# A graph attention and gated recurrent kernel: new orders of work on four engines, and a new prologue

## The edit

Prologue: x of batch 0 comes in two halves and its layer norm goes by halves; the weights are issued by ACT's queue; the row of e_j on all partitions is made by a product of a matrix of ones with diagonal matrices of e_j, without DRAM; six of the probT evictions' lower halves go to DVE; `h_tiles` and `norm1` of batch 1 and the edge tiles have new places. Body: `rstd1`, `norm1`, `dots` and `h_tiles` (now two halves) of b + 2 are moved earlier; POOL has `split_h(b + 1, 0, 0)` after the last `z_times_h`; ACT has `hnb_half(b, 2, 1)` ahead of `n_gate(b, 2, 0)`; DVE has `norm2` of the second half behind `n_input` and `new_h(b, 2, 0)` ahead of `n_input(b, 2, 1)`; PE has the first `neighbours` of the next batch between the two last `h_back`. Counts of semaphores and some places of tiles are changed to match, and are left out here.

```diff
+            for c in range(2):
+                sp.dma_start(x_nat[0][:, c * TH:(c + 1) * TH, :], x_v[0][:, c * TH:(c + 1) * TH, :]).then_inc(x0_loaded[c], 16)
+            for t in range(2):
+                sp.dma_start(adj_in[t][:], adj_v[0, t]).then_inc(adj_loaded[t], 16)
+            for c in range(2):
+                sp.wait_ge(x0_loaded[c], 16)
             sp.dma_start(x_nat[1][:], x_v[1]).then_inc(x_loaded, 16)
-            for t in range(TA):
+            for t in range(2, TA):
...
             def body(b, par, attend, prepare):
+                if prepare:
+                    rstd1(b + 2)
                 for l in range(L - 1):
                     z_times_h(b, l, 0)
                     z_times_h(b, l, 1)
                     split_h(b, l + 1, 0)
                     split_h(b, l + 1, 1)
-                    if prepare and l == 0:
-                        rstd1(b + 2)
                 if attend:
                     rstd2_half(b + 1, 0)
-                    split_h(b + 1, 0, 0)
                 z_times_h(b, L - 1, 0)
                 if attend:
                     rstd2_half(b + 1, 1)
                 z_times_h(b, L - 1, 1)
                 if attend:
+                    split_h(b + 1, 0, 0)
                     split_h(b + 1, 0, 1)
 
...
+            def load_weights():
+                for dst, src in ((w0[:], gat_w), (rows_in[0:2, :], gat_a.rearrange("(k p) o -> k (p o)", p=P)),
+                                 (rows_in[2:5, :], b_ih.rearrange("(g p) -> g p", p=P)),
+                                 (rows_in[5:8, :], b_hh.rearrange("(g p) -> g p", p=P))):
+                    act.dma_start(dst, src).then_inc(w0_loaded, 16)
+                for dst, src in ((wl_in.rearrange("p (l e) -> p l e", l=L), layer_w.rearrange("l d e -> d l e")),
+                                 (wih_in.rearrange("p (g f) -> p g f", g=3), w_ih.rearrange("(g p) f -> p g f", p=P)),
+                                 (whh_in.rearrange("p (g f) -> p g f", g=3), w_hh.rearrange("(g p) f -> p g f", p=P))):
+                    act.dma_start(dst, src).then_inc(w_loaded, 16)
+
+            def first_ej_half(c):
+                act.wait_ge(wide_ps, c + 1)
+                act.activation(ej[:, cols(c)], ps_x[c][:], ACT.Copy).then_inc(wide_done if c == 0 else row_done, 1)
+
+            def h_tiles(b, par, c):
+
+                act.wait_ge(rstd_done, c + 1 if b == 0 else ln_count(b))
                 if b > 1:
                     act.wait_ge(agg_ps, b * 2 - 2)
-                for t in range(T):
+                for t in range(c * TH, (c + 1) * TH):
                     last = act.activation(h_nat[par][:, t, :], x_nat[par][:, t, :], ACT.Relu, bias=shift[:, t:t + 1],
                                           scale=rstd[:, t:t + 1])
                 last.then_inc(h_done, 1)
...
             def first():
-                h_tiles(0, 0)
-                row_of_ej(0, 0)
+                load_weights()
+                h_tiles(0, 0, 0)
+                h_tiles(0, 0, 1)
+                first_ej_half(0)
+                first_ej_half(1)
                 leaky_tile(0, 0, 0, True)
                 for t in range(T):
                     if t + 1 < T:
                         leaky_tile(0, 0, t + 1, True)
                     if t >= 1:
-                        probT_tile(0, 0, t - 1)
+                        probT_tile(0, 0, t - 1, [0] if t >= 3 else [0, 1])
                     exp_tile(0, t)
-                    if t == 2:
-                        h_tiles(1, 1)
                     if t == TH + 2:
                         aggT_half(0, 0, 0, True)
-                probT_tile(0, 0, T - 1)
+                probT_tile(0, 0, T - 1, [0])
                 elu_exp(0, 0)
+                h0_half(0, 0, 0)
+                aggT_half(0, 0, 1, True)
...
                 if attend:
                     leaky_tile(a, a_par, 4)
+                if prepare:
+                    h_tiles(b + 2, par, 0)
+                if attend:
                     exp_tile(a, 3)
                 g_hi_half(b, 1, 0)
                 g_hi_half(b, 1, 1)
...
                 n_gate(b, 1, 0)
                 if attend:
                     leaky_tile(a, a_par, 6)
+                if prepare:
+                    h_tiles(b + 2, par, 1)
+                if attend:
                     exp_tile(a, 6)
-                if prepare:
-                    h_tiles(b + 2, par)
-                if attend:
                     aggT_half(a, a_par, 0)
                 hnb_half(b, 1, 1)
                 if attend:
...
                     h0T_half(a, a_par, 0)
...
+            def first_norm1(c):
+                dve.wait_ge(x0_loaded[c], 16)
+                for t in range(c * TH, (c + 1) * TH):
+                    last = dve.bn_stats(stats[:, t, :], x_nat[0][:, t, :])
+                last.then_inc(stats_done, 1)
+                dve.wait_ge(stats_done, c + 1)
+                for t in range(c * TH, (c + 1) * TH):
+                    last = dve.bn_aggr(mv[:, t, :], stats[:, t, :])
+                last.then_inc(mv_done, 1)
+
+            def first_dots(k, c, done):
+                dst = ej_col if k == 1 else ei[0]
+                for t in range(c * TH, (c + 1) * TH):
+                    last = dve.scalar_tensor_tensor(dot[:, k, t, :], h_nat[0][:, t, :], 1.0, w_rep[:, k, :], ALU.mult,
+                                                    ALU.mult, accum_out=dst[:, t:t + 1])
+                last.then_inc(*done)
+
+            def first_diag(c):
+
+                dve.wait_ge(first_ej, c + 1)
+                dve.wait_ge(const_done, 2)
+                col = ej_col[:, c * TH:(c + 1) * TH].rearrange("p (t o) -> p t o", o=1)
+                dve.tensor_tensor(diag[c][:], ident[:].rearrange("p (o j) -> p o j", o=1).broadcast_to([P, TH, P]),
+                                  col.broadcast_to([P, TH, P]), ALU.mult).then_inc(diag_done, 1)
+
+            def first_probT(t):
+                dve.wait_ge(probT_ps, 2 * t + 2)
+                dve.tensor_copy(probT[:, TH:T, tile_cols(t % TH)],
+                                bank_of("probT", 2 * t + 1, 0)[:].rearrange("p (j i) -> p j i", j=TH)
+                                ).then_inc(probT_dve, 1)
+
             def norm1(b, par):
...
-                norm1(0, 0)
+                first_norm1(0)
+                first_norm1(1)
                 setup_projections()
-                dots(0, 0)
-                setup_gates()
-                norm1(1, 1)
+                dve.wait_ge(setup_dve, 6)
+                dve.wait_ge(h_done, 1)
+                first_dots(1, 0, (first_ej, 1))
+                first_diag(0)
+                dve.wait_ge(h_done, 2)
+                first_dots(1, 1, (first_ej, 1))
+                first_diag(1)
+                first_dots(0, 0, (first_ej, 1))
+                first_dots(0, 1, (e_done, 2))
                 away_tile(0, 0, 0)
-                edge_tile(0, 0, 0)
                 for t in range(T):
                     scores(0, t)
+                    if t == 0:
+                        setup_gates()
+                    if t >= 3:
+                        first_probT(t - 1)
                     if t + 1 < T:
                         away_tile(0, 0, t + 1)
-                        edge_tile(0, 0, t + 1)
+                    if t < TA:
+                        edge_tile(0, 0, t)
+                    if t == TH:
+                        norm1(1, 1)
+                    if t == TH + 2:
+                        att_half(0, 0, 0, True)
+                first_probT(T - 1)
+                x1_half(0, 0, 0)
+                edge_tile(0, 0, TA)
+                edge_tile(0, 0, TA + 1)
                 setup_layer(0)
+                split_h0(0, 0, True)
+                edge_tile(0, 0, TA + 2)
+                edge_tile(0, 0, TA + 3)
+                att_half(0, 0, 1)
+                x1_half(0, 0, 1)
                 setup_layer(1)
-                att_half(0, 0, 0, True)
-                x1_half(0, 0, 0)
                 dots(1, 1)
-                att_half(0, 0, 1)
-                split_h0(0, 0, True)
-                x1_half(0, 0, 1)
+                split_h0(0, 1, True)
                 setup_layer(2)
-                split_h0(0, 1, True)
                 away_tile(1, 1, 0)
 
...
                     scores(a, 0)
                     away_tile(a, a_par, 1)
                     scores(a, 1)
+                if prepare:
+                    norm1(b + 2, par)
                 g_lo_half(b, 0, 0)
                 g_lo_half(b, 0, 1)
                 if attend:
...
                     scores(a, 3)
                     away_tile(a, a_par, 4)
                     edge_tile(a, a_par, 4)
-                if prepare:
-                    norm1(b + 2, par)
-                if attend:
                     scores(a, 4)
                 g_lo_half(b, 1, 0)
                 g_lo_half(b, 1, 1)
...
                     away_tile(a, a_par, 6)
                     edge_tile(a, a_par, 6)
                     scores(a, 6)
+                if prepare:
```

(109 more changed lines are left out.)

82 lines of the change are left out of this document (38 added, 44 removed).

## What the kernel has to compute

```python
# attention layer, on h = relu(layernorm(x))
Wh = h @ W
e = leaky_relu((Wh @ a1)[:, :, None] + (Wh @ a2)[:, None, :], 0.2)
e = where(adj > 0, e, -9e15)
x = x + elu(softmax(e, axis=2) @ Wh)
# gated recurrent layer, on h = relu(layernorm(x)), 3 steps
h_in = h
for i in range(3):
    m = h @ weight[i]
    aggr = einsum('bst,bsd->btd', adj != 0, m)
    h = gru_cell(aggr, h, w_ih, w_hh, b_ih, b_hh)   # gates r, z (sigmoid) and n (tanh)
x = x + h
```

## Where the time went without the edit

| What | Before |
|---|---|
| Median of 3 runs | 742.43 us |
| Profiled execution, its own time | 743.05 us |
| Span of the profile | 741.2 us |
| TensorE matmul busy | 644.1 us (87%) |
| VectorE busy | 533.8 us (72%) |
| ScalarE busy | 451.0 us (61%) |
| GpSimd busy | 288.5 us (39%) |
| Mean granted TensorE clock | 0.953 |
| Chain that ended last, by engine | PE 51%, DVE 21%, ACT 14%, POOL 7% |

### Its profile

The page is one execution under the profiler, slowest core; times in us unless marked ns, Lnnn a source line. Parts: engine busy times, 40 slices in busy tenths (PEclk is TensorE's granted clock), DMA queues, the critical chain, the costliest instruction groups (busy, mean ns, idle before and its releaser), DMA issues.

```text
span 741.2 us, 8817 instructions
## 1 busy us (share of the span) xinstructions
PE 644.1 (87%) x2845; PEld 474.4 (64%) x2845; DVE 533.8 (72%) x1218; ACT 451.0 (61%) x777; POOL 288.5 (39%) x295
## 2 busy tenths in 40 slices
PE   3587998979898998979889799897998979998996
PEld 2475756667575774658656586665756667666775
DVE  5768975669675795867947878567886679666444
ACT  2874866467774668556675576654857467754443
POOL 1104533335345153542623526325444335145442
PEclk9698999989999899999999899998999989999998
DMA  6421330113201231013310132012230113000101
GB/s 230 146 86 57 88 111 1 59 57 113 86 1 58 86 114 57 21 37 109 94 53 29 51 121 86 28 58 57 85 99 16 58 29 114 1 0 1 30 1 28
DMA packets 28670, 47.40 MB, mean 64 GB/s; under 512 B 1672, under 2 KB 19408, under 8 KB 28624
## 3 DMA queue, kind: packets, MB, share of 16 engines
q1 hardware_dynamic: 28624, 46.84, 19.9%
HBM read 42.60 MB, written 4.23 MB: 63 GB/s over the span
## 4 chain that ended last, share of the span: by engine, by line
PE 51%; DVE 21%; ACT 14%; POOL 7%; issue 6%; DMA 0%; DVEq 0%; POOLq 0%; ACTq 0%
PE ps_g L953 15%; PE ps_x L915 8%; PE ps_x L896 7%; ACT h_nat L350 3%; DVE hkT L724 3%; DVE nn L721 3%; DVE away L638 2%; ACT score L386 2%; DVE score L654 2%; PE ps_hn L896 2%; PE ps_x L936 2%; PE ps_r L963 2%; PE ps_r L964 2%; PE ps_r L962 2%; POOL zh L297 2%
## 5 line engine op out<-in xcount | busy, mean ns | idle before, releaser
L953 PE MATMUL ps_g<-edges,h_hi 128*128 128x512 f32 x384 | 163.1, 425 | 8.4 <-DVE h_lo L730 6.6
L953 PE MATMUL ps_g<-edges,h_lo 128*128 128x512 f32 x384 | 156.9, 409 | 0.0
L295 POOL TENSOR_SCALAR tz<-tz 128x512 f32<-128x512 f32 x48 | 29.7, 618 | 224.8 <-ACT tz L427 224.8
L386 ACT ACTIVATE score<-score,nmax 128x1024 f32<-128x1024 f32 x64 | 73.6, 1151 | 71.4 <-DVE nmax L654 71.3
L915 PE MATMUL ps_x<-probT,h_nat 128*128 128x512 f32 x224 | 99.4, 597 | 2.4 <-ACT probT L393 2.4
L953 PEld LDWEIGHTS ps_g<-edges,h_hi 128*128 128x128 f32 x384 | 77.1, 201 | 28.5 <-DVE h_lo L730 10.2
L896 PE MATMUL ps_x<-ident,score 128*128 128x128 f32 x512 | 72.6, 282 | 26.1 <-ACT aggT L401 15.1
L654 DVE CUSTOM_DVE_ANT_0 score<-score,away 128x1024 f32<-128x1024 f32 x64 | 89.2, 1394 | 7.8 <-ACT score L380 6.8
L896 PEld LDWEIGHTS ps_x<-ident,score 128*128 128x128 f32 x512 | 59.7, 145 | 42.4 <-ACT aggT L401 16.6
L953 PEld LDWEIGHTS ps_g<-edges,h_lo 128*128 128x128 f32 x384 | 76.7, 200 | 15.2
L393 ACT ACTIVATE probT<-ps_x 128x512 f32<-128x512 f32 x128 | 70.9, 596 | 13.3 <-PE ps_x L896 13.2
(11 more groups left out here) (133 smaller groups left out, 1331.6 us busy)
## 6 DMA issues: line engine op xcount, KB each, us to landing
adj_in<-in_adj SPq DMA_DIRECT2D x64, 512.0 KB, 3.3
x_nat<-in_x SPq DMA_DIRECT2D x8, 512.0 KB, 4.3
ej<-ej_kept_at SPq DMA_DIRECT2D x8, 512.0 KB, 3.6
out<-nn SPq DMA_DIRECT2D x16, 256.0 KB, 2.3
probT<-in_L_gnn_weight SPq DMA_DIRECT2D x1, 192.0 KB
probT<-in_L_gnn_w_ih SPq DMA_DIRECT2D x1, 192.0 KB
probT<-in_L_gnn_w_hh SPq DMA_DIRECT2D x1, 192.0 KB
ej_kept_at<-ej_row SPq DMA_DIRECT2D x8, 4.0 KB
```

Of the source, the lines that this page charges most:

```text
L386: act.activation(score[t % U][:], score[t % U][:], ACT.Exp, bias=nmax[:, t:t + 1], scale=-1.0, accum_out=rowsum[:, t:t + 1]).then_inc(exp_ ...
L953: last = pe.matmul(ps_g[c][:], part[:, s, :], edges[par][:, s, cols(c)], start=(s == 0 and part is h_hi), stop=(s == T - 1 and part is h_lo))
```

## A guess before measuring

TensorE was taken to bound the kernel from the second batch, busy 78.28 of 88.00 us. 742.4 - 45 (body) - 10 (prologue) = 687 us; the prediction said 689 us, range 674 to 710.

## Measured

Run time went down by 3.2%.

The changed kernel takes 718.49 us (median of 4 runs, 717.67 to 719.15), the kernel before 742.32 us beside it. The ratio is 0.9683, 95% interval 0.9657 to 0.9709: about 24 us faster, where 53 us were forecast.

A forecast was written before the change was run, and what follows sets the result against it.

The forecast's parts named there:

- the h tiles ahead of the copy: ScalarE in the body: eight h tiles, 3.17 us, no longer run right ahead of the aggT copy, whose wait is 2.5 us.
- named only as a risk: VectorE's order: early norm1 and dots wait for inputs, hold TensorE about 6 us a batch; 750 us, chance 0.04 slower.
- The first step that failed: Batch end: reordering POOL, VectorE and TensorE acts on the 4.66 us hkT wait and the 3.5 us clock loss.
- the greater part of 45: Body: 7.5 us a batch expected of 10.7 us for hkT, aggT and clock; six batches give 45 us.
- The seventh batch: Last batch: already has its neighbours early and gains nothing; its window holds 386 matmuls against 348.
- The second step that failed: Prologue: e_j without DRAM, six evictions to VectorE and h of batch 1 out of the tile loop; 10 us gained.
- the term: Prologue: ScalarE's 4.8 us wait for the spread e_j gives way to a matmul and two evictions; 10 us in all.
- the body's term: Body: 7.5 us a batch over the six batches that prepare a later one, 45 us.

## Review

### Why the prediction was right in direction and wrong in size

**The main cause of the 24 us.** The gain comes from the work that is done early for batch b + 2, not from the new end of the batch. That work is the layer norm of x (norm1 on VectorE, rstd1 on POOL), the eight h tiles on ScalarE and the dot products on VectorE. With all of it put back to its old places, and all the rest of the change kept, the kernel took 752.5 us against 718.5: these places are worth 34 us. In steps: the dots back, 718.4; the h tiles back too, 735.2 (16.8 us); norm1 and rstd1 back too, 752.5 (17.3 us). Against these 34 us stand 9.2 us that the new prologue loses. The path is that ScalarE copies aggT (the aggregated features, out of the bank that TensorE wants next) only after the h tiles, 3.2 us of work in its list, so that TensorE waits: 1.9 us with the late h tiles, 2.5 us with the late layer norm as well, which also brings back waits of 0.7 and 0.4 us for g_lo and probT. The rest is clock: with the old places the granted clock was 0.62 over the four microseconds behind the aggT wait. That the h tiles ahead of the copy were a cause was predicted and is right, at 2.8 us a batch. That the layer norm was as much of one was missed: its new place had been named only as a risk. Whether norm1 or rstd1 carries it is open, since they were put back together; that norm1's 2.3 us on VectorE held up the scores is argued and not shown.

**The first step that failed: the end of the batch.** It was predicted that POOL's z times h ahead of the split, the first half of the state ahead of the second n input, and a block of neighbours between the two turns back would take away most of TensorE's wait of 4.66 us for the new state (hkT) before it is turned back, and of the clock's fall behind it. The wait only moved: 0.37 us before the first turn back and 4.01 us before the second, after which the clock was 0.60 over four microseconds in the batch that was read. With the old end alone put back the kernel took 720.8 us, so the new end is worth 2.3 us in all and not the greater part of 45. Even this is hardly clear of the scatter: the intervals of the two ratios overlap. What was overlooked is the second half. Its last tanh stands in ScalarE's list behind the tiles of h0, these wait for POOL's rstd2, and that waits for norm2, which the change had just moved later. With the tanh put ahead of h0 the wait was 2.81 us and the kernel took 712.3 us, and then POOL's z times h for the second half, behind rstd2 in POOL's list, ended last (VectorE waited 1.23 us for it). To price an order one has to walk both halves to the last instruction.

**The seventh batch** was said to gain nothing. In fact it loses: its wait for hkT was 1.01 us with two blocks of neighbours ahead of the turn back, and is 4.01 us with one block between. From the end of the gates to the end of the next late neighbours TensorE took 11.0 us (677.0 to 688.0) before and takes 14.9 us (649.6 to 664.5) after, 3.9 us more for the same matmuls.

**The second step that failed: the prologue.** A gain of 10 us was predicted from e_j without DRAM, halves, and evictions shared with VectorE. It is a loss of 9.2 us: the kernel with the new body and the old prologue took 709.3 us against 718.5. ScalarE's wait of 4.8 us for e_j, the one wait that the term named, went from batch 0 but came back at batch 1, 4.72 us at 82.15 us, because e_j of batch 1 is now ready only at the very end of the prologue and still goes through DRAM. The gains at the head are small. The first scores are turned at 21.4 us instead of 23.8, and by the end of batch 0's aggregation 0.6 us is left of that. The prediction stopped there and did not price the tail, where one order became worse. TensorE takes a block of neighbours, which waits 4.3 us for h_lo, ahead of the second attention half, whose input was there before; with these two swapped the kernel took 713.0 us and its body began at 76.4 us instead of 79.8. The rest lies with h and e_j of batch 1, which come after all else: with the swap TensorE still waits 3.85 us for the dots and 4.45 us for the last layer weights behind them. Moving h of batch 1 late into the loop of tiles gained little, since TensorE then waited 5.33 us for ScalarE (715.1 us with both moves). A place that costs nothing was not found. The old prologue as a whole is the better one as measured; what of it makes the rest of the difference was not isolated.

**The sum.** Predicted were -45 us for the body and -10 us for the prologue. Measured are about -33 us (709.3 against 742) and +9.2 us. That the body still came to 33 us is in part luck: the end, from which the greater part was to come, gave 2 to 3 us, and 17.3 us came from the layer norm, which stood in no term. The time of 718.5 us lies above the range, which ended at 710; its width covered an error in the body's term, but not a prologue of the other sign.

On the clock: the rows of one batch show 0.50 and 1.00 and, where it changes within a stretch, means between. In the seventh batch the matmuls of neighbours start about 0.43 us apart after the wait of 4.01 us and 0.23 us apart later on, while TensorE works without a pause. The Trainium skill, in TensorE: Matmul & The Clock Gate, Part 1, states that the clock gate knows just two levels, half and full, and that activity releases it. This trace agrees, with 0.50 and 1.00 in its rows.

### What to carry to other kernels

When engines run fixed lists, a wait is removed only if every list that feeds it is walked to its last instruction; otherwise it moves to the next half, here from 4.7 us in one place to 4.0 us in another. Look first for work without a deadline that stands ahead of the copy that frees a bank: moving h tiles (3.2 us on ScalarE) and a layer norm (2.3 us on VectorE, and its rstd on POOL) gave 34 us over six batches. And price a prologue to the first instruction of the steady loop, since a faster head says nothing of the tail.

### What was not expected of the hardware

A wait of TensorE costs its length and, if the clock falls with it, more, and the length alone does not tell whether it falls. After the waits of 4.0 us it fell in all seven batches of the kernel after (0.50 to 0.66 over the next four microseconds). After the waits of 2.8 us, in the kernel with the last tanh ahead of h0, it stayed at 1.00 in five batches and fell to 0.57 in two; in the same kernel it fell to 0.57 after a wait of 1.80 us for g_lo, and not after three of 1.15 to 1.29 us. After the waits of 2.5 us for aggT it stayed at 1.00 in five of six batches of the kernel before, but with the old preparation and the new end it fell in all six, to 0.57 to 0.65.

So the parts of the change are not independent: in the batch that was read the same wait was dearer by 4 x 0.38 = 1.5 us. By a sum, and not by a run of its own, the new end without the early preparation gains nothing: 752.5 us with the new prologue, less the 9.2 us that this prologue loses, is 743.3 us, against 742.3 for the kernel before. What decides whether the clock falls was not isolated.
